# Both parts of the q and k rows in one load, two FFN weights loaded behind the rows, the gate's casts between pair 0's exponentials

## What was changed

The order of the two parts in k's stage and DRAM tensor is turned (low first). One load then brings both parts to slots 0 and 2, a second the high part to slot 1: 4 loads where there were 6 for each of q0 and k0, and 8 where there were 12 for pairs 4 to 7; the bytes stay the same. `hid` and `out` are loaded after the last row load, ahead of the maxima's rows; `gate` stays where it was. ScalarE casts the gate's two halves after the exponentials kt 1 and kt 2 of pair 0, not after kt 3.

```diff
-SLOT_PARTS = {"q": (0, 0, 1), "k": (0, 1, 0)}
+SLOT_PARTS = {"q": (0, 0, 1), "k": (0, 1, 1)}
+HI = {"q": 0, "k": 1}
...
-            for slot, part in enumerate(SLOT_PARTS[n]):
-                heads = parts[n][:, part].rearrange("(c s r) q -> s r c q", s=2, r=DH)
+            both = parts[n].rearrange("(c s r) p q -> s (r p) c q", s=2, r=DH)
+            high = parts[n][:, HI[n]].rearrange("(c s r) q -> s r c q", s=2, r=DH)
+            for heads, slot, step in ((both, 0, PITCH // 2), (high, 1, PITCH)):
                 for s in range(2):
-                    rows = slice(STRIP * s + slot, STRIP * (s + 1), PITCH)
+                    rows = slice(STRIP * s + slot, STRIP * (s + 1), step)
                     dst = qpad[rows, 2 * c0 + s:2 * c1:2] if n == "q" else kring[rows, c0:c1]
                     queue.dma_start(dst.bitcast(F32), heads[s][:, c0:c1]) \
...
             sp.wait_ge(S["gen_ps"], NCHUNK)
-            for n in ("gate", "hid", "out"):
-                load(fw_raw[n][:], dram[f"{n}_wT"], f"{n}_loaded")
+            load(fw_raw["gate"][:], dram["gate_wT"], "gate_loaded")
...
             for n in "qk":
                 load_rows(sp, n, 1)
+            for n in POOL_FFN:
+                load(fw_raw[n][:], dram[f"{n}_wT"], f"{n}_loaded")
 
             for i, c in enumerate(ROW_PAIRS):
                 sp.wait_ge(S["mrow"], i + 1)
...
-                f(stage[n, m][:, 0], tn[:, i % 2], ACT.Identity, bias=pv(bqk, 2 * "qk".index(n) + m)) \
+                f(stage[n, m][:, HI[n]], tn[:, i % 2], ACT.Identity, bias=pv(bqk, 2 * "qk".index(n) + m)) \
...
                     f(pbuf[:, slot:slot + 2, kt], st_ps[kt % 2][:], ACT.Exp, scale=float(DH) ** -0.5) \
                         .then_inc(S["exp"], 1)
+                    if c == 0 and kt in (1, 2):
+                        high_ffn(kt - 1, kt)
...
-                if c == 0:
-                    high_ffn(0, 2)
...
-                        pe.wait_ge(S["q0_ring"], 6 * 16)
-                        pe.wait_ge(S["k0_ring"], 6 * 16)
+                        pe.wait_ge(S["q0_ring"], 4 * 16)
+                        pe.wait_ge(S["k0_ring"], 4 * 16)
...
-                        pe.wait_ge(S["ring1"], 12 * 16)
+                        pe.wait_ge(S["ring1"], 8 * 16)
```

More of the change, by code:

```diff
@@ L898, in low_qk @@
                 dve.wait_ge(S["qk_hi"], i + 1)
-                stt(stage[n, m][:, 1], tn[:, i % 2], pv(bqk, 2 * "qk".index(n) + m), stage[n, m][:, 0].bitcast(F32),
+                stt(stage[n, m][:, 1 - HI[n]], tn[:, i % 2], pv(bqk, 2 * "qk".index(n) + m), stage[n, m][:, HI[n]].bitcast(F32),
                     ALU.add, ALU.subtract).then_inc(S["qk_lo"], 1)
```

## The program it belongs to

```python
q, k, v = split(x @ W_q.T), split(x @ W_k.T), split(x @ W_v.T)
attn = softmax(scale * einsum('bnqd,bnkd->bnqk', q, k))
x = x + a_alpha * (merge(attn @ v) @ W_o.T)
n = ada_rmsnorm(x, t, ffn_gamma_w, ffn_beta_w)
x = x + f_alpha * ((silu(n @ gate_w.T) * (n @ hidden_w.T)) @ out_w.T + out_b)
```

## Baseline

| | |
|---|---|
| Time, median of three runs | 213.09 us (212.62 to 213.73) |
| Profiled execution | 212.91 us, span 211.1 us on the slowest core |
| Spans of the eight cores | 205.8 to 211.1 us |
| TensorE matmuls busy | 183.2 us, 87% |
| VectorE, ScalarE, GpSimd busy | 138.1, 98.9, 61.6 us |
| Maxima on VectorE (L931) | 64 reduces of 686 ns; 16 of them between 101.1 and 113.5 us |
| Store of k0's parts issued, of k1's parts issued | 85.01 us, 99.05 us; k1's landed at 103.1 us |
| Store of q0's parts, issued by ScalarE at 84.36 us | 5.8 us to landing |
| Granted TensorE clock, 98 to 106 us | 0.79; 1.00 in the stretches of 8 us on either side |

### One profiled run, no edit

One profiled execution on the slowest core, in us unless ns is written; L12 is line 12 of the kernel. 1 busy time (PEld: TensorE's weight loads), 2 busy tenths in 40 slices (PEclk: granted clock), 3 DMA queues, 4 the chain that ended last, 5 costly groups with the idle time before them and its releaser, 6 DMA issues.

```text
span 211.1 us, 3075 instructions; the slowest of 8 cores (205.8 to 211.1 us)
## 1 busy us (share of the span) xinstructions
PE 183.2 (87%) x1138; PEld 124.2 (59%) x1138; DVE 138.1 (65%) x294; ACT 98.9 (47%) x152; POOL 61.6 (29%) x68
## 2 busy tenths in 40 slices
PE   4979999998895688895998998979897999999990
PEld 1467655565532145584765445443487999999850
DVE  0678996918648335897688779660157787887552
ACT  2465222211411115374298558758973764355442
POOL 4303000010236508654403993994160000000000
PEclk9999999999999999999699999999999999999999
DMA  4999999999999659924572000000000000000002
GB/s 110 270 317 371 332 335 329 356 338 349 338 340 341 208 188 251 359 66 130 197 198 63 2 1 4 0 1 1 3 0 0 3 0 3 2 2 3 0 0 101
DMA packets 7808, 31.21 MB, mean 148 GB/s; under 512 B 1344, under 2 KB 2032, under 8 KB 5232
## 3 DMA queue, kind: packets, MB, share of 16 engines
q1 hardware_dynamic: 7360, 29.95, 43.2%
q10 hardware_dynamic: 432, 1.05, 1.6%
HBM read 28.35 MB, written 2.62 MB: 147 GB/s over the span
## 4 chain that ended last, share of the span: by engine, by line
PE 53%; DMA 16%; DVE 10%; ACT 8%; SPq 7%; issue 2%; POOL 1%; POOLq 1%; ACTq 0%; DVEq 0%
PE pair L1024 17%; SPq L324 7%; DMA chunk<-in_gen_w 6%; PE pair L1261 6%; PE pair L1247 5%; PE gate_ps L1024 4%; PE val_ps L1024 4%; PE pair L1240 4%; PE gen_down_ps L1055 4%; DMA up_raw<-in_up_wT 4%; DMA q_parts<-q_stage 3%; PE y_ps L1105 2%; DMA k_parts<-k_stage 2%; DMA kring<-k_parts 2%; ACT pbuf L494 1%
## 5 line engine op out<-in xcount | busy, mean ns | idle before, releaser
L931 DVE TENSOR_REDUCE mx<-pair 128x1 f32<-128x512 f32 x64 | 41.1, 686 | 11.4 <-PE pair L1240 11.1
L494 ACT ACTIVATE pbuf<-pair 128x1024 f32<-128x1024 f32 x32 | 31.9, 1021 | 19.2 <-PE pair L1247 10.8
L1240 PE MATMUL pair<-kring,qpad 128*128 128x512 f32 x64 | 24.8, 435 | 5.4 <-DMA kring<-k_parts 3.5
L1247 PE MATMUL pair<-qpad,kring 128*128 128x512 f32 x64 | 20.9, 417 | 1.1 <-ACT pbuf L494 1.1
L1240 PEld LDWEIGHTS pair<-kring,qpad 128*128 128x128 f32 x64 | 12.3, 194 | 15.2 <-DVE mx L931 5.3
L1261 PE MATMUL pair<-pbuf,vaug 128*32 128x512 f32 (+1 forms) x160 | 15.4, 512 | 0.0
L1247 PEld LDWEIGHTS pair<-qpad,kring 128*128 128x128 f32 x64 | 11.6, 193 | 6.1 <-ACT pbuf L494 3.3
L1055 PE MATMUL gen_down_ps<-chunk,cond 128*32 128x512 f32 x96 | 12.6, 603 | 1.6 <-DMA chunk<-in_gen_w 1.6
L494 ACT ACTIVATE p_hi<-pf 128x256 fp32r<-128x256 f32 x16 | 6.7, 418 | 12.1 <-DVE pf L706 12.1
L494 ACT ACTIVATE qT<-qT_ps 128x1024 bf16<-128x1024 bf16 x4 | 4.1, 1018 | 17.3 <-PE qT_ps L1095 17.3
L390 POOL TENSOR_TENSOR rows_lo<-xres,rows_hi 128x256 fp32r<-128x256 f32 x3 | 2.0, 679 | 34.8 <-DVE rows_hi L787 34.8
(11 more groups left out here) (249 smaller groups left out, 461.4 us busy)
## 6 DMA issues: line engine op xcount, KB each, us to landing
chunk<-in_gen_w SPq DMA_DIRECT2D x16, 1024.0 KB, 18.8
up_raw<-in_up_wT SPq DMA_DIRECT2D x4, 512.0 KB, 9.2
down_raw<-in_down_wT SPq DMA_DIRECT2D x1, 1024.0 KB, 13.4
fgate_raw<-in_gate_wT SPq DMA_DIRECT2D x1, 1024.0 KB, 6.7
fhid_raw<-in_hid_wT SPq DMA_DIRECT2D x1, 1024.0 KB, 10.4
fout_raw<-in_out_wT SPq DMA_DIRECT2D x1, 1024.0 KB, 12.5
k_parts<-k_stage SPq DMA_DIRECT2D x2, 512.0 KB, 4.7
qpad<-q_parts SPq DMA_DIRECT2D x6, 128.0 KB, 3.0
```

The costliest lines, as they stand in the source:

```text
L494: return nc.scalar.activation(out, in_, fn, **kw)
L931: v.tensor_reduce(mx[:, n:n + 1], mx_bank((hd, qt)), AX, ALU.max).then_inc(S["mx"], 1)
L1240: mm(mx_bank((hd, qt)), qpad[:, hd, qt * P:(qt + 1) * P], kring[:, hd // 2, :], start=True, stop=True) \
L1247: ins = mm(st_ps[kt % 2][:, hd % 2], kring[:, c, kt * P:(kt + 1) * P], qpad[:, hd, :], start=True, stop=not by_diag)
```

## Expected

TensorE was taken as nearly always busy except for two row-load stops, VectorE then becoming the brake. Of 3.5 us lead at pair 2, about 2 stay behind the weights: 213.1 less about 2.2 is 210.9 us, range 208.0 to 213.3.

## On the chip

Slower: a run takes 2.7% more time than it did.

| | before | after |
|---|---|---|
| Time, median | 213.07 us (212.62 to 213.73, 4 runs) | 218.78 us (218.50 to 219.09, 4 runs) |
| Ratio | | 1.0266 (95% interval 1.0235 to 1.0296) |
| Span of the profiled execution, slowest core | 211.1 us (core 0) | 217.1 us (core 4) |
| Spans of the eight cores | 205.8 to 211.1 us | 212.8 to 217.1 us |
| Mean span of the eight cores | 208.6 us | 214.6 us |

The account below looks back on a forecast made before the run.

Parts of the forecast that it names:

- The first stop, for k0's rows: TensorE's 2.55 us stop for k0's rows and about 1.7 us of slow matmuls after it go: up to 4.2 us.
- Eight issues instead of twelve: Row loads of pairs 4 to 7: fewer issues save 2.4 us; the last rows land near 106 us, not 113.6.
- VectorE becomes the brake: Before pair 2: 16 maxima of 0.69 us keep VectorE until about 110 us, leaving 3.5 us of lead.
- The row of maxima lands near 112 us: Pair 2's row, behind 2 MB estimated at 6 us, lands near 112 us; pair 2 starts about 2 us earlier.
- The slow clock as part of the other side only: At pair 2, slow matmuls costing 1.7 us were counted only if TensorE idles 4 us there.
- The likeliest case: Whole kernel: pair 2 starts about 2 us before 113.9 us, giving 210.9 us; faster by over 0.5% had chance 0.74.
- The other side: Pair 2's row waits until 114 us, TensorE idles 4 us: about 214.5 us; slower by over 0.5% had chance 0.09.
- The small row may slip through between the weights: Pair 2's row passes between the weights, the whole 3.5 to 5 us stay: 208.5 us; no separate chance given.
- Later stages keep the lead: Stages after pair 2's start are TensorE's and keep the lead of about 2 us.
- GpSimd has time for the later `hid`: GpSimd needs hid only at 121 us, while hid and out leave near 103 us.
- ScalarE's casts fall in gaps: ScalarE's moved casts fall in gaps and are worth 0.4 us at most.

## Looking back

### Why the prediction was wrong

The main cause of the measured 5.7 us: the change puts the loads of two FFN weights, `hid` and `out`, 2 MB together, in front of the small DMA that brings pair 2's row of maxima, and TensorE, whose order is fixed, stands for that row for 3.4 to 6.2 us on every core and then works at half clock for some microseconds. With the weights issued just behind that DMA instead, and all else as changed, the kernel took 211.56 us against 218.78. With the weights back in front of all rows it took 211.31 us. With the weights moved alone, in the kernel before, it took 220.17 us.

The prediction named this wait, but made it small: it put the end of the row loads at 106 us and the row of maxima at 112 us, and counted nothing for a slow clock behind the wait. These are the steps that failed; the others are taken in order.

- *The first stop, for k0's rows, goes, with its slow clock, worth up to 4.2 us.* Right on the mechanism: on the slowest core q0's store, issued by ScalarE, landed 2.6 us after its issue instead of 5.8, the row loads began at 88.3 us instead of 90.2, k0's rows landed at 96.7 us where 95 was forecast, and none of the eight cores stopped for them any more. Worth less in time: the loads of two slots and the moved casts together, with the weights left in front, also cleared that stop and gave 1.3 us by the ratio (0.9939).
- *Eight issues instead of twelve save another 2.4 us, and the rows of pairs 4 to 7 land near 106 us.* The first term that was mis-sized. The issues of the last set did shorten, from 7.5 to 5.1 us, but the time from the first of them to the last landing hardly did: 9.9 us on the mean of the eight cores before, 9.6 us with the weights issued behind pair 2's row, so 0.3 us were saved and not 2.4. With the weights right behind the row loads, as the change has them, it was 11.5 us on the mean (10.4 to 13.3 us by core). The prediction counted the issues, 0.6 us each, and neither the time of their 1.5 MB nor the weights' share of the DMA engines, which were 98% busy from 106 to 114 us on the slowest core.
- *VectorE becomes the brake, with 16 maxima of 0.69 us, and leaves 3.5 us of lead at the start of pair 2.* It happened: 24 reduces ran back to back in 15.1 us from 95.05 us. With the weights issued behind pair 2's row, the pair started at 106.8 to 109.6 us, 3.5 us ahead of the kernel before on the mean of the eight cores (107.8 and 111.3 us).
- *The row of maxima lands near 112 us, so 2 us of the lead stay.* This is the step that failed. The mechanism was named, its size was not right. The prediction took 106 us for the end of the row loads and 6 us for the 2 MB behind them. The row loads ended at 108.1 to 112.4 us by core, `out` landed 5.2 to 6.8 us later, and TensorE had the row of maxima at 114.3 to 117.4 us. So the 2 MB were sized about right, and the 2.3 to 5.4 us by which the row was late come from the row loads ahead of them, that is from the term above. Pair 2 started 4.2 us later than before on the mean, not 2 us earlier.
- *The slow clock as part of the other side only.* The likeliest case counted nothing for it, though it kept a stop of about 2 us at pair 2. The trace before left this open: a stop of 2.55 us had brought 3.4 us at half clock on one core, one of 2.75 us on another core none. In the runs with the weights elsewhere, stops of 1.99, 2.28 and 2.29 us around pairs 2 and 3 each brought 3.4 us of it. The measured stops brought 3.4 to 10.2 us on every core, about 3 us of time on the slowest.
- *The other side: the row waits until 114 us, for 214.5 us.* Right way, 4.3 us short: the row came at 114.3 to 117.4 us by core, and the slow clock lasted longer than the one stretch it was taken from. *The small row may slip through between the weights*: even in a queue of its own it came late, and the kernel took 216.54 us.
- *Later stages keep the lead.* With the weights in front of all rows they did: on the mean of the eight cores pair 2 started 2.1 us earlier than before and the span was 1.5 us shorter. With the weights behind pair 2's row 3.5 us became 1.1 us: pair 3's row, then behind the weights, was waited for 1.2 us on the mean, and two cores had 3.4 us at half clock; the rest is not accounted for.
- *GpSimd has time for the later `hid`; ScalarE's casts fall in gaps.* GpSimd took `hid` at 118.0 us, straight after the gate's halves and 3.4 us after `hid` had landed, so it did not wait. The casts (1.05 us each) ran at 100.05 and 101.91 us in gaps of 0.6 us between exponentials, so that the next exponential began 1.87 us after the last one and not 1.62; TensorE did not stop there. What they are worth was not tried by itself.

### What to carry to other kernels

Before a bulk load is moved back "behind" something, list what is issued after it and is small but waited for, and put the bulk load behind the first of those, or leave it where it was; here two issues in the other order were worth 7.2 us. The next small transfer behind it then pays a part: pair 3's row was waited for 0.5 to 2.3 us. Size the delay by all bytes that are still under way at that moment, not by the bulk load alone, and allow for the slow clock that can follow a stop of TensorE. Another queue helped only in part: moving the small transfer to it took 2.2 of the 5.7 us back and left 1.5 to 4.7 us of waiting.

### What the runs showed of the hardware

- A transfer of a few rows of 512 bytes in a queue of its own still moved only 5 to 9 us after its first issue began, by core, while another queue held 2 MB: on the slowest core its issue began at 108.4 us, and its own packets, 0.03 us each, ran from 113.4 to 115.2 us, while 90% of the weights' packets had ended by 115.1 us. With the weights issued behind it, its first packet ran 1.3 us after the issue began (105.8 and 107.1 us). That fits the Trainium skill, page "DMA: Bandwidth & Descriptors", section "Issuing engines are not separate DMA queues", by which DMAs of all issuing engines run on the same 16 DMA engines and interleave.
- The same page of the Trainium skill, section "Queues, rings and completion order", has each DMA engine take turns between queues after a whole packet of some 9 to 17 descriptors. I had hoped that smaller descriptors would make a turn shorter and so the wait; with pieces of 2 KB per partition it stayed (ratio 1.0178 after 1.0165). Whether the small transfer waits in the DMA engines or before it reaches them stays open: the issuing of the pieces itself slowed to 1.2 us each on average, which would fit the second, and nothing here tells them apart.
- The clock's share of the loss was read from the trace and not tried by itself.
